# All loads and stores in one order on one DMA queue, at most two under way

**Profiler page.** The page is one execution under the profiler, slowest core; times in us unless marked ns, Lnnn a source line. Parts: engine busy times, 40 slices in busy tenths (PEclk is TensorE's granted clock), DMA queues, the critical chain, the costliest instruction groups (busy, mean ns, idle before and its releaser), DMA issues.

```text
span 2610.0 us, 105265 instructions
## 1 busy us (share of the span) xinstructions
PE 2321.9 (89%) x50176; PEld 976.1 (37%) x50176; DVE 1386.6 (53%) x2499; ACT 1045.8 (40%) x593; POOL 63.0 (2%) x309
## 2 busy tenths in 40 slices
PE   0398899989989899998999989899899989989898
PEld 0143333334434333343433434334343434434343
DVE  7779424873258642695318843288434883235500
ACT  0144343444434444344344434444343443434444
POOL 0000000000000000000000000000000000000000
PEclk9999899999999999999999989999999999999999
DMA  9594799929999299983999659994799928993285
GB/s 399 219 364 161 288 422 424 413 99 371 423 423 378 101 400 423 421 331 132 414 422 419 262 201 423 423 422 178 289 423 424 417 109 353 423 417 153 76 353 238
DMA packets 117358, 850.20 MB, mean 326 GB/s; under 512 B 13248, under 2 KB 13504, under 8 KB 14656
## 3 DMA queue, kind: packets, MB, share of 16 engines
q1 hardware_dynamic: 68976, 498.53, 47.2%
q10 hardware_dynamic: 47952, 344.92, 31.9%
HBM read 499.17 MB, written 344.23 MB: 323 GB/s over the span
## 4 chain that ended last, share of the span: by engine, by line
PE 81%; DVE 11%; issue 3%; DMA 3%; ACT 2%; ACTq 0%; POOL 0%; SPq 0%; DVEq 0%
PE acc L804 44%; PE acc L779 37%; DVE y_stats L566 4%; DVE s_stats L545 2%; DVE y_stats L545 2%; ACT slots L459 2%; DMA slots<-x 1%; DMA out<-slots 1%; DMA bias_in<-b 1%; DMA slots<-layer_out 1%; PE acc L755 0%; PE acc L735 0%; DVE y_agg L642 0%; DMA layer_out<-slots 0%; DVE minus_var L605 0%
## 5 line engine op out<-in xcount | busy, mean ns | idle before, releaser
L459 ACT ACTIVATE slots<-acc,out_bias 128x2048 f32<-128x2048 f32 (+1 forms) x544 | 1026.7, 1892 | 1393.8 <-PE acc L779 721.2
L804 PE MATMUL acc<-slots,w_conv 32*32 32x512 f32 (+1 forms) x33280 | 1269.3, 604 | 58.0 <-issue 53.5
L779 PE MATMUL acc<-slots,w_conv 32*64 32x512 f32 x16640 | 1061.3, 609 | 48.9 <-issue 26.3
L804 PEld LDWEIGHTS acc<-slots,w_conv 32*32 32x32 f32 x33280 | 584.5, 103 | 723.5 <-issue 573.9
L566 DVE BATCH_NORM_STATS2 y_stats<-slots 128x6 f32<-128x510 f32 x1056 | 647.6, 678 | 196.8 <-ACT slots L459 196.4
L779 PEld LDWEIGHTS acc<-slots,w_conv 32*64 32x64 f32 x16640 | 367.0, 133 | 702.4 <-issue 672.1
L545 DVE BATCH_NORM_STATS2 y_stats<-slots 128x6 f32<-128x512 f32 x516 | 316.6, 679 | 576.4 <-DMA slots<-x 576.4
L545 DVE BATCH_NORM_STATS2 s_stats<-slots 128x6 f32<-128x512 f32 x508 | 311.4, 677 | 25.1 <-DMA slots<-x 25.1
L735 PE MATMUL acc<-moments,const_t 128*128 128x2 f32 x32 | 8.0, 319 | 117.9 <-DVE moments L599 61.4
L422 POOL COPY slots<-edge_t 128x16 f32<-128x16 f32 x264 | 44.4, 207 | 1317.5 <-DMA slots<-layer_out 1029.7
L443 ACT ACTIVATE root<-minus_var 128x1 f32<-128x1 f32 x16 | 3.2, 203 | 149.0 <-DVE minus_var L605 146.1
(11 more groups left out here) (57 smaller groups left out, 143.0 us busy)
## 6 DMA issues: line engine op xcount, KB each, us to landing
slots<-x SPq DMA_DIRECT2D x399, 1024.0 KB, 14.6
out<-slots ACTq DMA_DIRECT2D x256, 1024.0 KB, 12.3
layer_out<-slots ACTq DMA_DIRECT2D x72, 1028.0 KB, 15.8
slots<-layer_out SPq DMA_DIRECT2D x72, 1028.0 KB, 11.3
x_strip<-strips SPq DMA_DIRECT2D x8, 528.0 KB, 29.0
const_t<-consts ACTq DMA_DIRECT2D x1, 365.5 KB, 3.4
w_base<-w ACTq DMA_DIRECT2D x1, 160.0 KB, 7.5
w_base<-w ACTq DMA_DIRECT2D x1, 128.0 KB, 9.9
```

Of the source, the lines that this page charges most:

```text
L459: return nc.scalar.activation(to, source, ACT.Identity, bias=out_bias[:, bias:bias + 1], scale=1.0)
L779: last = nc.tensor.matmul(acc[t % 2][64 * half:64 * half + 64, a, :], w_conv[q, w + 64 * dt:w + 64 * dt + 64], moving, start=start and dt ...
L804: last = nc.tensor.matmul(to, w_conv[q, z:z + 32], moving, start=start and dt == 0, stop=not start and dt == 1, skip_group_check=True)
```

**Starting point.**

- median of the runs: 2622.62 us
- profiled execution, its time and its span: 2611.78 us, span 2610.0 us
- TensorE matmuls busy: 2321.9 us (89%)
- VectorE / ScalarE busy: 1386.6 / 1045.8 us
- mean granted TensorE clock: 0.974
- DMA moved: 850.20 MB, mean 326 GB/s
- queue of SyncE (loads) / of ScalarE (stores): 498.53 MB / 344.92 MB
- queue of instructions (q8): 394 packets, 6.46 MB

**Reference program.**

```python
def _gn(v, G=4, eps=1e-5):                       # group norm, 4 groups of 2 channels
    g = v.reshape(B_, G, C_ // G, H_, W_)
    m = jnp.mean(g, axis=(2, 3, 4), keepdims=True)
    s = jnp.var(g, axis=(2, 3, 4), keepdims=True)
    return ((g - m) / jnp.sqrt(s + eps)).reshape(v.shape)

def reference(x, L0_conv_weight, L0_conv_bias, L1_conv_weight, L1_conv_bias):
    # x is (8, 8, 1024, 1024) float32; both convolutions are 3x3, pad 1, 8 channels to 8
    x = x + _L0_conv_ref(_gn(x), L0_conv_weight, L0_conv_bias)
    x = x + _L1_conv_ref(_gn(x), L1_conv_weight, L1_conv_bias)
    return x
```

**Patch.** Stores move from ScalarE's queue to SyncE's. All transfers are sorted by planned time; before each, SyncE waits until the one before the last has landed. Visits (rows above 3) and the loads of x beyond the kept rows also wait for a step of TensorE.

```diff
+            def wait_turn(stay):
+                if stay.kind == "visit" and stay.b and visit_row(stay.m) > 3:
+                    sp.wait_ge(conv_done, step_0(stay.b - 1, visit_row(stay.m) - 4) + 1)
+                if stay.kind == "x" and stay.m >= kept(stay.b):
+                    sp.wait_ge(conv_done, step_0(stay.b, stay.m - 6) + 1)
+
             def load(stay):
+                wait_turn(stay)
                 if stay.after:
                     wait_free(stay.after)
...
+            transfers = [(stay.at, "load", stay.kind, stay.b, stay.m) for stay in stays.values()]
+            for b in range(B):
+                transfers.append((clock(step_0(b - 1, 10)) if b else -100, "strip", "", b, 0))
+                transfers += [(clock(step_0(b, l)) + 1.6, "spill", "", b, l) for l in range(SPILL)]
+                transfers += [(clock(step_1(b, k)) + 1.6, "out", "", b, k) for k in range(ROWS)]
+            under_way = deque()
             sp.wait_ge(zeroed, 1)
...
+            for _, what, kind, b, m in sorted(transfers):
+                if len(under_way) == 2:
+                    sp.wait_ge(*under_way.popleft())
+                if what == "load":
+                    load(stays[kind, b, m])
+                    under_way.append(landed(stays[kind, b, m]))
...
+                elif what == "spill":
+                    store_y(b, m)
+                    under_way.append(stored(stays["x", b, m]))
+                else:
+                    store_out(b, m)
+                    under_way.append(stored(y_stay(b, m + 1)))
...
@@ scalar
                 for l in range(YROWS):
                     evict_y(b, l)
-                    if l < SPILL:
-                        store_y(b, l)
...
                     evict_out(b, k)
-                    store_out(b, k)
```

More of the change, by code:

```diff
@@ L1 @@
-from collections import namedtuple
+from collections import deque, namedtuple
 from contextlib import ExitStack
@@ L147, in layout_constants @@
     return np.concatenate(parts, 1).astype(np.float32)
-Stay = namedtuple("Stay", "kind b m slot after loads stores")
+Stay = namedtuple("Stay", "kind b m slot after loads stores at")
 def clock(t):
@@ L195, in plan_stays @@
         free.append((until, slot))
-        stays[kind, b, m] = last[slot] = Stay(kind, b, m, slot, last[slot], n_loads[slot], n_stores[slot])
+        stays[kind, b, m] = last[slot] = Stay(kind, b, m, slot, last[slot], n_loads[slot], n_stores[slot],
+                                              max(at, since))
     return stays, n_stores
@@ L378, in load_strip, with store_y, store_out @@
                 sp.dma_start(x_strip[:, :, :, :, :, :].rearrange("p k h a f l -> p (k h a f l)"), strips[b]).then_inc(strip_landed, 16)
-            sp.wait_ge(zeroed, 1)
[L381 to L386, removed]
+            def store_y(b, l):
+                sp.wait_ge(evicted, evictions(step_0(b, l)))
+                sp.dma_start(mid[b, l], place("x", b, l)).then_inc(slot_stored[stays["x", b, l].slot], 16)
+            def store_out(b, k):
+                sp.wait_ge(evicted, evictions(step_1(b, k)))
+                sp.dma_start(out[b, k], x_view(y_place(b, k + 1))).then_inc(slot_stored[y_stay(b, k + 1).slot], 16)
+            transfers = [(stay.at, "load", stay.kind, stay.b, stay.m) for stay in stays.values()]
[4 more added lines that the diff above has]
+            under_way = deque()
+            sp.wait_ge(zeroed, 1)
+            for _, what, kind, b, m in sorted(transfers):
[4 more added lines that the diff above has]
+                    under_way.append(landed(stays[kind, b, m]))
+                elif what == "strip":
+                    load_strip(b)
+                    under_way.append((strip_landed, 16 * (b + 1)))
+                elif what == "spill":
[4 more added lines that the diff above has]
+                    under_way.append(stored(y_stay(b, m + 1)))
+            for n in range(SLOTS):
+                sp.wait_ge(slot_stored[n], 16 * n_stores[n])
         @block.gpsimd
@@ L484, in evict_out @@
                       3).then_inc(evicted, 1)
[L486 to L492, removed]
             take_root(x_chain, chain_x(0) + 12)
@@ L511, in _ @@
                     evict_out(b, k)
-                    store_out(b, k)
-            for n in range(SLOTS):
-                act.wait_ge(slot_stored[n], 16 * n_stores[n])
         @block.vector
```

**Outcome.** Run time went up by 6.1%.

The changed kernel takes 2769.91 us (2764.93 to 2787.5), the kernel before 2622.35 us on the same chip: a ratio of 1.061 (1.058 to 1.065), 6.1% slower. Its profiled execution has a span of 2764.2 us, 154.2 us more than before. TensorE is busy 2306.1 us, 15.8 us less than before, so its idle time grew by 170 us. The mean granted clock is 0.94 (0.974 before).

What follows compares the result with a forecast made beforehand. TensorE was taken to bound the kernel, busy 89% of the span, but slowed where DMA queues are full. 2622 - 60 - 16 + 15 gave about 2561 us, between 2470 and 2680.

Steps and rivals of the forecast that it cites:

- Two make 2.5 us each: DMA queue: a 1 MB transfer lands in about 5.0 us, so two under way nearly fill the engines.
- The strongest way to the other side: Layer 1: 57 strictly ordered transfers at 2.9 us take 165 us, 15 us more per image, ending near 2700 us; slower 0.28.
- If a quarter of the slowness goes, that is 60 us: Full-DMA stretches: TensorE about 15% slow, 240 us in all; a shorter backlog recovers a quarter.
- The late wait for a spilled row: Chain's 15.7 us store then 14.0 us load: shrinks by perhaps 2 us for each of 8 images, 16 us.
- Small losses, 15 us together: SyncE stuck on one wait while another transfer could go, and a start fed by two loads: 15 us lost.

**Why the prediction was wrong.**

Main cause: the limit of two transfers under way starves the DMA engines. With only the limit raised from two to three the kernel's ratio to before fell from 1.061 to 1.013, and with no limit it was 1.020, so the limit costs 4.0% of the 6.1%. With two under way a 1 MB load took a median 6.0 us to land, one each 3.0 us, and full windows of 50 us moved 350 to 376 GB/s, where the kernel before moved up to 423 GB/s. The other 2.0% comes with one queue in one order: that alone, without the limit and without the pacing of loads by TensorE's steps, took 2667.07 us, ratio 1.020. The pacing alone, added to the kernel before, gave 0.999 (0.997 to 1.001).

Point by point:

- "Two make 2.5 us each": this is the step that failed. It took the fixed part of a transfer from one lone small load (365.5 KB in 3.4 us, so 2.5 us beyond its data) and added 2.5 us of data to get 5.0 us for 1 MB, just enough to leave no gap. Measured was 6.0 us. The fastest landed in 3.8 us, sooner than the sum has it; the median, with two that share the engines, did not. The margin was none: the forecast needed the landing to be at most twice 2.5 us, and 20% over it went straight into the rate. The Trainium skill, "DMA: Bandwidth & Descriptors", section "Anatomy of one DMA — SWDGE (gpsimd) path", gives about 2.0 us fixed plus the bytes at 436 GB/s, for a path issued by GpSimd. By that, as an estimate, 1 MB lands in 4.4 us, and a limit of two would not starve the engines; the 6.0 us measured here on SyncE's queue with two under way disagree, and the measurement decides.

- The strongest way to the other side was the right mechanism and came out larger than its price. It said that layer 1 moves 57 transfers in 32 steps, and that at 2.9 us each they take 165 us, 15 us more for each image, with the end near 2700 us. In image 1's layer 1, from 605 to 770 us of the trace, the changed kernel issued 55 transfers in 165 us, 3.0 us for each. Over the first seven images layer 1 took 172 us in the mean against 156 before, so 17 us more for each, 117 us together. What the price left out is layer 0, 40 us more over the eight images: there too TensorE now waited for x, 73 us, where before it never did. TensorE's stops also brought its clock down, from a mean of 0.974 to 0.94, which is part of these times.

- "If a quarter of the slowness goes, that is 60 us": the forecast had TensorE some 15% slower while the DMA engines are full, and counted on a shorter backlog to give a quarter of that back. TensorE does run faster with a short backlog, and its rate gained more than the quarter, but the time gained nothing. This table counts matmuls per busy us in all windows of 10 us from 260 us on with a granted clock of at least 0.99, TensorE busy over 9 us and 360 to under 400 GB/s moved:

| kernel | windows | matmuls per us |
|---|---|---|
| two under way | 61 | 24.3 |
| two, without the pacing | 59 | 24.4 |
| three | 82 | 23.7 |
| four | 31 | 22.9 |
| no limit | 40 | 23.1 |
| before | 12 | 23.0 |

  In its own full stretches, at 400 GB/s and more, the kernel before made 22.6 in a us (110 windows), and below 150 GB/s 25.3. So the limit of two won back about half of the slowness or more, and it did so at like GB/s: not the bytes alone matter but also the limit on transfers under way. One queue or two makes no such difference (no limit 23.1, before 23.0), nor does the pacing. TensorE's waits for "issue" go the same way: 13 us in all with two, 48 with three, 83 with four, 92 without a limit, 80 before. That it is instructions which wait behind the backlog fits this and is not shown. The gain could not be cashed with two, since TensorE then waited for data: it was busy 15.8 us less, at a lower mean clock, and idle 170 us more. With three under way it was busy 24 us less than with four, and the kernel 18 us faster.

- The late wait for a spilled row should shrink by 2 us for each of 8 images, 16 us: the reverse. There was next to nothing to win, as the pair of store and load was in the chain of one image before, image 1, and TensorE waited for spilled rows 0.3 us in all. A single transfer lands sooner, but one queue in one order served the spilled rows later: waits of TensorE for them grew to 142.5 us with the limit of two, and were still 28 us with one queue, one order and the pacing but no limit.

- "Small losses, 15 us together" for SyncE stuck on one wait and a start fed by two loads: mis-sized. One queue in one order cost 2.0%: 53 us with the pacing, 56 us without. In the kernel without limit and pacing SyncE stood 1530 us before stores, waiting for evictions. 44 of the 53 us by which its span grew lie in layer 1 of the first seven images, and at the end of that layer a store of 19 to 21 us and then the load of a spilled row, 12 to 14 us, are in the chain of six images, where before they were in that of one. TensorE's waits for spilled rows were 19 us of it; what makes up the rest the traces don't settle, nor whether the one queue or the one order does it.

- That one queue brings no rate of its own, tacitly assumed, held. Without a limit the single queue reached 423 GB/s in its fullest window of 50 us, as two queues did before. The Trainium skill, "DMA: Bandwidth & Descriptors", section "Issuing engines are not separate DMA queues", says that DMAs started by the scalar, sync or gpsimd engine run on the same 16 DMA engines; the trace agrees, with 423 GB/s from one queue and from two.

**What to carry to other kernels.**

A limit on transfers under way is priced by landing time over the limit, and the landing time that counts is the one under load: here 1 MB took 6.0, 7.8 and 9.3 us with two, three and four under way, so two gave one each 3.0 us and three one each 2.6 us. Where the sum of bytes nearly fills a stage, leave a margin above "just enough". A short backlog can speed a busy TensorE, so if one queue has to carry all, look for the smallest limit that nearly fills the engines rather than for none: here three took 2644.11 us, four and no limit 2662 to 2663 us. Stores that wait for compute are better kept off the engine whose loads others wait for, or the order is priced by a run: one queue in one order cost 2.0% here, though not shown is how much of it the order makes.

**What the runs showed of the hardware.**

- The DMA engines' busy share does not tell whether they are fed: with two transfers under way it was 0.94 to 0.99 at 350 to 376 GB/s in full windows of 50 us, before 1.01 at 423 GB/s.
- At like GB/s and full granted clock TensorE's rate differed with the limit on transfers under way: 24.3 matmuls per busy us with two, 23.7 with three, 22.9 with four, 23.1 with no limit.
- Where TensorE stopped for a few us between steps, the granted clock fell in the middle of a layer: to 0.83, 0.66 and 0.83 in windows of 10 us in which it was busy 5.66, 5.45 and 4.86 us. In the window of 10 us between the first two it was busy 8.78 us at a clock of 1.00.
